# First FFN: the first layer in five blocks of 4, 4, 8, 8, 8 experts, and all eight result tiles turned before any is given back

### What is the reference?

```python
def ffn(x, Wc, bc, W1, b1, W2, b2):            # 32 experts, 4 sets, groups of 32 tokens
    grouped = x.reshape(b, s // g, g, d)
    logits = einsum('bntd,des->bntes', grouped, Wc) + bc + tie
    perm = logits == max(logits, axis=-3)       # each expert and set picks one token
    permuted = einsum('bntd,bntes->bnesd', grouped, perm)
    inner = relu(einsum('bnesd,esdf->bnesf', permuted, W1) + b1)
    result_permuted = einsum('bnesf,esdf->bnesd', inner, W2) + b2
    return einsum('bnesd,bntes->bntd', result_permuted, perm)

x = x + 0.5 * ffn(layernorm(x))                 # first FFN, changed here
x = x + attention(layernorm(x))                 # 16 heads of 64, causal, 2 null keys
x = x + 0.5 * ffn(layernorm(x))                 # second FFN
```

### What was edited?

The first FFN's first layer goes in blocks of 4, 4, 8, 8, 8 experts in place of eight blocks of 4. ScalarE rounds two of the four sets of blocks 0, 2 and 4, and three of blocks 1 and 3; before it was three of every block, and VectorE takes the rest. The steps of the second layer stay at 4 experts. All eight tiles are turned, then all are given back, in place of six turned, one given, one turned, one given, one turned, six given. VectorE copies tiles 1 and 3 and ScalarE the other six; before, they took turns. VectorE's first add into `x` comes after its last copy instead of before it. The transfers of `w_out`, `w_qT` and `dist` wait for 5 steps of the second layer, not 6. In the second FFN the blocks stay as they were; its turning has 4 tiles, of which VectorE copies 1 and 3 as before.

```diff
-    INNER = 4 if opening else 8
-    INNER_STEPS = NE // INNER
+    SIZES = (4, 4, 8, 8, 8) if opening else (8, 8, 8, 8)
+    BLOCKS = len(SIZES)
+    mine = lambda b: slice(sum(SIZES[:b]), sum(SIZES[:b + 1]))
...
-    by_act = lambda j: NS - 2 if not opening and j == 0 else NS - 1
+    by_act = lambda b: NS - 2 if b in ((0, 2, BLOCKS - 1) if opening else (0,)) else NS - 1
...
-        turn = lambda j: ("act", "dve")[j % 2]
+        turn = lambda i: "dve" if i in (1, 3) else "act"
+        turned_by = lambda i: sum(turn(k) == turn(i) for k in range(i + 1))
+        block_of = lambda j: sum(OUTER * j >= mine(b).stop for b in range(BLOCKS))
...
-                sp.wait_ge(r_full, 3 * STEPS // 4)
+                sp.wait_ge(r_full, 5)
                 opening["sync_later"](sp)
...
-                for k in range(INNER):
-                    e = INNER * j + k
+                for k in range(SIZES[j]):
+                    e = mine(j).start + k
...
-            for j in range(INNER_STEPS):
+            for j in range(BLOCKS):
                 second_of(j)
-                if j + 2 < INNER_STEPS:
+                if j + 2 < BLOCKS:
                     first(j + 2)
...
-            for i in range(min(tiles, TURNED)):
+            for i in range(tiles):
                 turned(i)
-            given = 0
-            for i in range(TURNED, tiles):
-                give(given)
-                turned(i)
-                given += 1
-            for i in range(given, tiles):
+            for i in range(tiles):
                 give(i)
...
-            for i in range(0, tiles, 2):
-                keep_turned("act", act, i)
+            for i in range(tiles):
+                if turn(i) == "act":
+                    keep_turned("act", act, i)
...
-            for i in range(1, tiles, 2):
-                if tiles > TURNED and i == tiles - 1:
-                    add_output(0)
-                keep_turned("dve", dve, i)
+            for i in range(tiles):
+                if turn(i) == "dve":
+                    keep_turned("dve", dve, i)
             for m in range(tiles // 2):
-                if m or tiles <= TURNED:
-                    add_output(m)
+                add_output(m)
```

More of the change, by code:

```diff
@@ L176, in ffn @@
         twice = lambda a, n: a.unsqueeze(1).to_broadcast([P, TWICE, n]) if TWICE > 1 else a
-        turn = lambda j: ("act", "dve")[j % 2]
-        h_bank = lambda j: ps[H_BANKS[j % len(H_BANKS)]][:, 0:INNER * TWICE * NG].rearrange("p (e n) -> p e n", e=INNER)
+        turn = lambda i: "dve" if i in (1, 3) else "act"
+        turned_by = lambda i: sum(turn(k) == turn(i) for k in range(i + 1))
+        h_bank = lambda j: ps[H_BANKS[j % len(H_BANKS)]][:, 0:SIZES[j] * TWICE * NG].rearrange("p (e n) -> p e n", e=SIZES[j])
+        block_of = lambda j: sum(OUTER * j >= mine(b).stop for b in range(BLOCKS))
         raw = lambda j: h_bank(j)[:, :, 0:NG]
@@ L279, in second @@
             def second(j):
-                block = (OUTER * j) // INNER
+                block = block_of(j)
                 if loaded and j == 0:
@@ L300, in second_of @@
                 for j in range(STEPS):
-                    if (OUTER * j) // INNER == block:
+                    if block_of(j) == block:
                         second(j)
@@ L323, in turned @@
                 if i >= TURNED:
-                    pe.wait_ge(rt_by[turn(i - TURNED)], (i - TURNED) // 2 + 1)
+                    pe.wait_ge(rt_by[turn(i - TURNED)], turned_by(i - TURNED))
                 for g in range(PER):
@@ L330, in give @@
             def give(i):
-                pe.wait_ge(rt_by[turn(i)], i // 2 + 1)
+                pe.wait_ge(rt_by[turn(i)], turned_by(i))
                 for g in range(PER):
@@ L431, in _ @@
             act.wait_ge(hidden_zeroed, 2)
-            for j in range(INNER_STEPS):
+            for j in range(BLOCKS):
                 act.wait_ge(raw_ready, j + 1)
-                mine = slice(INNER * j, INNER * j + INNER)
                 for s in range(by_act(j)):
                     rows = slice(F * s, F * s + F)
-                    ins = nc.scalar.activation(hb[rows, mine, s, :], raw(j)[rows, :, :], ACT.Relu)
+                    ins = nc.scalar.activation(hb[rows, mine(j), s, :], raw(j)[rows, :, :], ACT.Relu)
                 ins.then_inc(h_by["act"], 1)
@@ L523, in _ @@
             done = 0
-            for j in range(INNER_STEPS):
+            for j in range(BLOCKS):
                 dve.wait_ge(h_full, j + 1)
-                mine = slice(INNER * j, INNER * j + INNER)
-                nc.vector.tensor_tensor(raw(j), raw(j), b1[:, mine].unsqueeze(2).to_broadcast([P, INNER, NG]), ALU.add).then_inc(raw_ready, 1)
+                nc.vector.tensor_tensor(raw(j), raw(j), b1[:, mine(j)].unsqueeze(2).to_broadcast([P, SIZES[j], NG]), ALU.add).then_inc(raw_ready, 1)
                 dve.wait_ge(raw_ready, j + 1)
@@ L531, in _ @@
                     rows = slice(F * s, F * s + F)
-                    ins = nc.vector.tensor_scalar(hb[rows, mine, s, :], raw(j)[rows, :, :], 0.0, None, ALU.max)
+                    ins = nc.vector.tensor_scalar(hb[rows, mine(j), s, :], raw(j)[rows, :, :], 0.0, None, ALU.max)
                 if by_act(j) < NS:
                     ins.then_inc(h_by["dve"], 1)
-                while done < STEPS and (OUTER * done) // INNER < j:
+                while done < STEPS and block_of(done) < j:
                     keep_results(dve, done)
```

### Where does the old version spend its time?

The page is one execution under the profiler, slowest core; times in us unless marked ns, Lnnn a source line. Parts: engine busy times, 40 slices in busy tenths (PEclk is TensorE's granted clock), DMA queues, the critical chain, the costliest instruction groups (busy, mean ns, idle before and its releaser), DMA issues. The chain is left out here.

```text
span 245.2 us, 7344 instructions; the slowest of 8 cores (244.6 to 245.2 us)
## 1 busy us (share of the span) xinstructions
PE 230.7 (94%) x2769; PEld 198.9 (81%) x2769; DVE 181.8 (74%) x499; ACT 162.9 (66%) x427; POOL 105.4 (43%) x281
## 2 busy tenths in 40 slices
PE   6888999998999999999999999999999999977995
PEld 3467887897768989989989988988989889864894
DVE  3575767476788798799898887979889888165543
ACT  3564581747479868979958959969967879343321
POOL 7387744402567483276158366068155000122000
PEclk9999999799999999999999999999999999999999
DMA  5985451000000000000000000000000000000001
GB/s 117 274 331 219 168 180 80 4 0 0 0 3 1 4 0 0 4 3 0 3 4 1 0 3 4 0 3 1 3 4 0 3 0 4 0 4 0 5 3 43
DMA packets 3507, 9.04 MB, mean 37 GB/s; under 512 B 528, under 2 KB 2448, under 8 KB 3088
## 3 DMA queue, kind: packets, MB, share of 16 engines
q1 hardware_dynamic: 3472, 8.58, 11.1%
HBM read 8.31 MB, written 0.26 MB: 35 GB/s over the span
## 5 line engine op out<-in xcount | busy, mean ns | idle before, releaser
L1097 ACT ACTIVATE a_prob<-a_prob,a_neg_max 128x1024 f32<-128x1024 f32 (+3 forms) x64 | 53.5, 838 | 16.7 <-DVE a_neg_max L1219 16.6
L1219 DVE CUSTOM_DVE_ANT_0 a_prob<-a_ring,dist,a_null_min 128x512 f32<-128x512 f32 (+1 forms) x64 | 45.0, 738 | 10.6 <-PE a_ring L947 10.6
L955 PE MATMUL a_ring<-ident,a_prob 128*128 128x128 f32 x320 | 42.4, 275 | 0.2 <-ACT a_vectors L1118 0.2
L955 PEld LDWEIGHTS a_ring<-ident,a_prob 128*128 128x128 f32 x320 | 35.6, 141 | 3.3 <-issue 1.7
L1090 ACT COPY a_probT<-a_ring 128x512 f32<-128x512 f32 (+1 forms) x64 | 31.1, 528 | 3.3 <-PE a_ring L955 2.9
L973 PE MATMUL a_outT<-a_probT,a_v 128*64 128x128 f32 x480 | 28.6, 275 | 0.0
L973 PEld LDWEIGHTS a_outT<-a_probT,a_v 128*64 128x64 f32 x480 | 26.0, 137 | 2.5 <-issue 2.1
L860 POOL TENSOR_TENSOR a_square<-a_vectors 128x512 f32<-128x512 f32 x21 | 21.6, 1041 | 9.0 <-ACT a_vectors L1132 3.7
L1004 PE MATMUL a_ring<-wh,a_xh 128*128 128x256 f32 (+2 forms) x72 | 24.3, 337 | 0.9 <-ACT a_vectors L1132 0.4
L1219 DVE CUSTOM_DVE_ANT_0 a_prob<-a_ring,dist,a_half_min 128x512 f32<-128x512 f32 (+1 forms) x32 | 20.9, 668 | 1.6 <-PE a_ring L947 1.5
L827 POOL TENSOR_TENSOR a_unit<-a_vectors,a_rnorm 128x512 f32<-128x512 f32 x21 | 21.7, 1044 | 0.4 <-POOLq L64 0.4
(11 more groups left out here) (186 smaller groups left out, 482.2 us busy)
## 6 DMA issues: line engine op xcount, KB each, us to landing
w<-in_W SPq DMA_DIRECT2D x1, 2048.0 KB, 12.4
w<-in_W SPq DMA_DIRECT2D x2, 1024.0 KB, 9.9
w_all<-in_w_qkv SPq DMA_DIRECT2D x1, 960.0 KB, 5.8
w_all<-in_w_qkv SPq DMA_DIRECT2D x1, 768.0 KB, 6.9
x<-in_x SPq DMA_DIRECT2D x2, 256.0 KB, 4.0
wo<-in_w_out SPq DMA_DIRECT2D x1, 512.0 KB, 5.1
wqT<-in_w_qT SPq DMA_DIRECT2D x1, 512.0 KB, 6.0
dist<-in_dist SPq DMA_DIRECT2D x1, 512.0 KB, 7.0
```

The lines of the kernel that those rows point to most:

```text
L955: ins = nc.tensor.transpose(bank[:, P * (j % 4):P * (j % 4) + P], prob[t][:, h, P * j:P * j + P], ident[:, :])
L1097: nc.scalar.activation(p, p, ACT.Exp, bias=neg_max[a][:, t, h:h + 1], scale=-1.0, accum_out=row_sum[a][:, t, h:h + 1]).then_inc(exp_done[t ...
L1219: nc.vector.tensor_tensor_reduce(out=prob[t][:, h, first:end], in0=bank[:, 0:end - first], in1=dist[:, N - wide(t) + first:N - wide(t) + e ...
```

### What were the times without the change?

| | us |
|---|---|
| median of 3 runs (247.02 to 277.56) | 247.72 |
| the profiled execution | 246.95 |
| its span, first to last instruction, slowest core | 245.2 |
| spans of the 8 cores | 244.6 to 245.2 |
| granted clock of TensorE, mean over the span | 0.993 |
| TensorE busy, share of the span | 94% |
| TensorE busy from 22.3 to 34.0 us (the steps of the two layers) | 11.28 of 11.70 |
| TensorE busy from 34.5 to 40.7 us (turning and giving) | 6.15 of 6.20 |
| granted clock from 22.3 to 45.5 us | 1.00 |
| granted clock from 45.5 to 47.4, and 47.4 to 49.4 us | 0.61, 0.51 |
| granted clock from 49.4 us on | 1.00 |
| transfer of the later attention weights: issued at 24.96 us, to landing | 5.8 |

### Did it help?

The edit saved 1.1% of the run time.

The changed kernel takes 244.91 us (median of 4 runs, 244.37 to 245.20). The ratio to the kernel before is 0.9891, with a 95% interval of 0.9861 to 0.9922: about 2.7 us less (1.9 to 3.4). The prediction was 245.4 us, range 244.2 to 246.8. One execution of the kernel before took 277.56 us and is left out of the ratio: in a like one of a later series (278.33 us) the cores of one die ran at a granted clock of 0.82 to 0.85. The profiled execution took 244.99 us, and its spans by core are these (before: 244.6 to 245.2, all at clock 0.992 or 0.993). The columns are the span and the mean granted clock.

What follows compares the result with a forecast made beforehand. TensorE was taken to pace the two layers, VectorE's adds and statistics the first FFN's end. Savings of 1.4 and 0.8 us, 2.2 in all, took 247.7 to 245.5 us; predicted 245.4, range 244.2 to 246.8.

Steps and rivals of the forecast that it cites:

- Switches: Two FFN layers on TensorE: each switch costs about 0.11 us; blocks of 8 make six fewer, saving about 0.7 us.
- Waits for the rounding: Second layer's last step: its 0.51 us wait for ScalarE's rounding should vanish with a block of 8 done two steps ahead.
- Halving the rounding of block 0: Start of the second layer: halving this rounding lets it begin about 0.25 us earlier.
- larger blocks would be rounded in time: Roundings of about 1.2 us for a block of 8 fit behind two steps of 1 us and a first layer.
- Turning: End of the first FFN: VectorE's first add at about 4.1 us, end at 7.2 in place of 8.0, saving 0.8 us.
- The feared delay by the 1.8 us copy of the attention weights: Slower case: this ScalarE copy slips against the six turned copies, costing the gain twice over; then about 248.3 us.
- The half clock: After the first FFN: the half-clock stretch from 45.5 to 49.4 us should move along with attention's earlier start.

### Why was the prediction right, and which terms were mis-sized?

**The main cause.** TensorE sets the pace of the two FFN layers, and they now take less of its time: 10.59 us in place of 12.25 from the second layer's first load to the turning (on seven of eight cores), and 1.70 in place of 1.94 ahead of it. The 1.66 us have two halves, each measured by itself. One is the waits for a rounded block. When the old kernel, with its blocks of 4, issued the first layer three blocks ahead instead of two, the stretch fell from 12.25 to 10.85 us. Of these 1.40 us, 0.59 is a first layer that moved out of the stretch (a period of 1.48 less a following step of 0.89), and 0.81 is waiting. The other half is the switches between the layers: one more pair of them, put into the changed kernel, made it 0.28 us longer (10.59 to 10.87), and the change takes three pairs out, 0.84 us. 0.81 + 0.84 = 1.65. In time, the new blocks with the old turning took 245.64 us, ratio 0.9931 (0.9916 to 0.9947), and the new turning with the old blocks took 247.10 us, ratio 0.9978 (0.9962 to 0.9995). The product of the two is 0.9909, inside the interval of the whole change.

**Switches: the step was right, the size low.** The forecast took each switch as 0.11 us of gap and six fewer as 0.7 us. The measured price is 0.28 a pair, 0.84 in all. By the loads it is 0.12 us from a step to a first layer, 0.04 back, 0.08 because the last load of a step is not overlapped by the next one where a first layer follows (a step alone takes 0.97 us, one that another step follows 0.89), and 0.05 because a first layer of 8 takes 0.65 us and two of 4 take 0.70; that adds up to 0.29. The gap of 0.11 that the forecast read ahead of a step was 0.04 of switch and 0.07 of waiting. The Trainium skill, in "TensorEngine Tiling (Array Packing)", section "Key Properties", says that changing the tiling mode drains TensorE. The trace agrees in direction: the first layer loads 128x32 and the second 128x128, and the change to 128x32 leaves 0.12 us without a load, three times the change back.

**Waits for the rounding: one of them was missed.** The forecast counted only the 0.51 us ahead of the last step, which the profile names as a wait. The waits measured 0.81 us. The rest was in the steady part, where every other step waited for its rounding. These rows of the kernel before show it once, by name:

```profile
24.86 0.35 PEld L276 LDWEIGHTS f_ps<-f_G,w 128*32 128x32 f32 x32
25.37 0.97 PEld L295 LDWEIGHTS f_ps<-hb,w 128*128 128x128 f32 x8 [0.16 <-ACT hb L438]
```

From a first layer's loads to the next step the gaps before the change were 0.04, 0.16, 0.04, 0.11, 0.04, 0.09 us, and three blocks ahead it is 0.04 every time. A period of 1.54 us that was read as TensorE's own was 1.48 and a short wait. With the switches this is how the forecast of 1.4 us for the two layers became 1.9.

**Halving the rounding of block 0: right.** Forecast 0.25 us, measured 0.24: with three sets of every block left on ScalarE, TensorE's first step began 1.94 us after the first layer on seven cores, and with the halves 1.70. The halves of the third and the fifth block gave nothing: without them the stretch stayed at 10.59 us on six cores. That larger blocks would be rounded in time was right (three roundings took 1.15 us, forecast 1.2), but only by 0.05 us for the third block without its halves.

**Turning: the step was right, the size high.** Forecast 0.8 us, measured 0.57 (8.00 to 7.43), the same with the old blocks of 4. The forecast let VectorE's first add start 4.1 us after the turning begins and the second right behind it, at about 4.5, so that the end came at 7.2. Its own terms don't give 4.1: 3.5 us for the turns and four gives of 0.21 are 4.34. And the wait was put on the wrong add. The first add needs two tiles given back, the second needs four, and it is this second arrival that sets the end, before the change too (5.37 us) and after it (4.79). The forecast left out the 0.16 us between the last turn and the first give, and that VectorE starts about 0.3 us after a pair's last load. With both, the second pair comes at 3.64 + 4 x 0.21 + 0.3 = 4.78 us, and 2.64 us of adds and statistics lead to 7.43. The first add came at 4.36, later than before (4.21), and this cost nothing. VectorE copying four tiles instead of two, in the new order, left the turning at 7.43 us, so the order of turning and giving gives the gain, not the shares of ScalarE and VectorE. Whether VectorE's first add stands ahead of or behind its last copy was not varied by itself. The feared delay by the 1.8 us copy of the attention weights didn't come, even with the old blocks, where that copy ends 0.7 us after the turning has begun.

**The half clock: this step missed.** The forecast let the stretch at half clock move along with the rest. On core 0 it was 45.9 to 49.3 us before and 44.0 to 47.4 after, as long as it was, but the first FFN had moved by 3.4 us. Before the change it began 2.8 to 3.4 us after the last statistics on seven cores and 4.9 on core 3. After it it began 3.6 to 4.9 us after them on five cores and didn't come at all on three. The part behind the last statistics became 0.15 us longer on the mean of the cores.

**The sum.** 1.4 + 0.8 = 2.2 us was forecast, 1.9 + 0.57 = 2.47 was measured in the first FFN, and 2.7 us (1.9 to 3.4) in the time. Two errors of size, one each way, nearly cancel; that the forecast time is within 0.5 us is in part luck. The mean of the cores' spans fell by 2.4 us (244.8 to 242.4), which is the first FFN's 2.41 us on that mean, 0.18 us less ahead of it, where nothing was changed, and 0.15 us more behind it.

### What carries over to other kernels?

When two kinds of products alternate on TensorE, price the pair of switches with everything in it: the two gaps, the last load that the next one no longer overlaps, and the fixed part of each group (here 0.16, 0.08 and 0.05 us). And look at the small gaps of a steady loop one by one: a loop in which TensorE is 96% busy (11.28 of 11.70 us here) may wait in every other turn for a chain through two other engines, and issuing one block further ahead, or blocks twice as large, takes that away. What follows such a loop on another engine must be timed from the arrival of the last operand, not from the end of that engine's previous work.

### What did the runs show of the hardware?

**TensorE waits for its own instructions.** In the changed kernel's core 6, the slowest, TensorE stands in the middle of a run of second-layer loads with no wait that the profile names:

```profile
25.00 1.64 PEld L298 LDWEIGHTS f_ps<-hb,w 128*128 128x128 f32 x14
27.11 0.30 PEld L298 LDWEIGHTS f_ps<-hb,w 128*128 128x128 f32 x2 [0.47 <-issue]
```

The other cores run the same 16 loads in 1.86 us. That pause is the 0.56 us of core 6's 11.15 against 10.59. With the new blocks and the old turning it came behind the same 14th load on cores 0, 1 and 7, and with VectorE copying four tiles on cores 1 and 5. A second place, the 23rd load of a first layer of 8, showed in three kernels. Here are both in one core (core 1, VectorE copying four tiles):

```profile
23.00 0.28 PEld L279 LDWEIGHTS f_ps<-f_G,w 128*32 128x32 f32 x23
23.62 0.46 PEld L279 LDWEIGHTS f_ps<-f_G,w 128*32 128x32 f32 x41 [0.34 <-issue]
...
25.89 1.64 PEld L298 LDWEIGHTS f_ps<-hb,w 128*128 128x128 f32 x14
27.79 0.30 PEld L298 LDWEIGHTS f_ps<-hb,w 128*128 128x128 f32 x2 [0.26 <-issue]
```

The place is fixed by the count of instructions and not by the work. With the last block's first layer split, the pause (0.25 to 0.28 us on cores 0, 2 and 3, and 0.87 on core 5) comes at the same count, though this is now behind 6 loads of a first layer. With the old blocks of 4 and the new turning it comes there too, on core 5, and again in a first layer. Counted in TensorE's records (loads, products and its sequencer's own) the two places are 256 apart. The trace also has the packets of a queue that the page marks as instructions:

```profile
q8 instruction: 22, 0.36, 0.6%
```

These 22 packets have 16384 bytes each, and TensorE has 5717 records in the changed kernel, 22.3 times 256. On core 6 one of them landed at 25.78 us, 1.33 us before the pause ended. Over the eight cores of the eight kernels the two places are passed 128 times. In 25 of them TensorE paused, by 0.09 to 0.96 us (against the quickest core of the same kernel), and each pause ended 1.26 to 1.57 us after the last such packet had landed; the 103 passages without a pause came 1.43 to 3.76 us after it. The Trainium skill, in "Runtime: NRT & Kernel Launch", section "Instruction fetch mechanics", says that each engine's instructions are fetched by DMA in blocks of 16 KiB, 256 instructions, and that the cost of crossing a block boundary is mostly hidden. The trace agrees with the blocks, and with "mostly": seven of the changed kernel's eight cores show nothing there. No run moved a boundary by itself, so the cause rests on this agreement of places and times. At the second place seven cores of the kernel before came 2.28 to 2.66 us after the landing and one 1.57; in the changed kernel the seven cores without a pause came 1.55 to 1.89 us after it. So a tighter TensorE loop leaves less to hide the fetch under, and a part of a gain on TensorE can go back on whichever core is slowest. With the old blocks and the first layer three blocks ahead, pauses at the first place made the second layer begin 0.2 to 0.4 us late on three cores.

**The half clock after the first FFN comes late, early or not at all, by core.** Core 0 and core 1 of the changed kernel, the same stretch (us, busy of PE, PEld, DVE, ACT and POOL, granted clock, DMA share, GB/s):

```profile
core 0: us, PE busy (x) PEld busy (x) DVE busy (x) ACT busy (x) POOL busy (x), PEclk, DMA share, GB/s
...
44.00:46.00 2.00, 1.92 (x9) 1.92 (x10) 0.99 (x3) 1.49 (x4) 0.00 (x0) 0.50 0.03 8
```

```profile
core 1: us, PE busy (x) PEld busy (x) DVE busy (x) ACT busy (x) POOL busy (x), PEclk, DMA share, GB/s
...
44.00:46.00 2.00, 1.41 (x13) 1.17 (x12) 0.40 (x2) 1.98 (x7) 0.00 (x0) 1.00 0.06 12
```

Core 0 has half of 2.4 GHz, core 1 all of it. Before the change all eight cores fell to half for some microseconds between 44 and 50 us, after keep-alive products and small products with waits between them; after it five fell. From the last statistics to the first large product of the attention it is 6.54 us on the three that didn't fall and 6.93 or 6.94 on the five that did. Three of these (cores 0, 5, 6) are still at half clock for 1.1 to 1.4 us when those products start, the other two for 0.1 us. The three pay for it: the rest of their program, from the last statistics on, takes 203.2 to 203.4 us against 202.3 to 202.4. This makes up to 1.1 us between cores of one execution, nearly half of what the change brings. The kernel before showed it on one core already. Its core 3 fell last of the eight, was at 0.53 from 48 to 50 us where the others were at 0.66 to 0.96, and took 203.4 us for the rest against 202.5 to 202.7.
